# Block maxima of the second product's weight units: one strided f32 maximum on VectorE in place of ScalarE magnitudes and a bf16 tree

## The chip, the cores and the metric

The kernel runs on all 8 cores of one Trainium2 chip. Each core computes one batch element of 4096 tokens by 1024 channels, with its own copy of all weights, and no core talks to another. The metric is the device time in microseconds of the slowest core.

## The reference, cut to what matters

```python
xn = layernorm(x)
s  = attn(xn)                       # FFT over chunks of 64, attention on the low
                                    # frequencies, gated causal convolution on the high ones
h  = block_quant(xn) @ block_quant(w_fc).T + b_fc        # 1024 -> 4096
y  = block_quant(gelu(h)) @ block_quant(w_proj).T + b_proj   # 4096 -> 1024
out = x + s * silu(y)

def block_quant(v):                 # blocks of 32 along the last dim
    amax  = max(|v|) over the block
    scale = 2 ** (floor(log2(max(amax, 2**-126))) - 3)
    return round(v / scale) * scale
```

Both weight matrices are quantized in blocks of 32 along the dimension that the product sums over. `w_proj` is the second product's weight; its blocks are what the change is about.

## The kernel before, in words

**Stages.** A core runs through four of them. First the mixing stage: LayerNorm statistics, the Fourier matmuls, convolution, its pointwise product and the gate, in four groups. Then the attention on the low frequencies, eight batches `b`, one for each half of the complex input and pair of heads. Then the output projection and the first quantized tokens. Last the feed-forward stage, 16 tiles of 256 tokens, which takes two thirds of the time.

**The weight units.** All through the first two stages the weights are quantized beside the other work, in 32 units of 128 by 2048 f32 values (1 MB each). `SEQ` gives the order: units 0 to 15 in time are pieces of `w_fc`, units 16 to 31 are pieces of `w_proj`. SyncE loads unit `n` into one of two staging slots of `wst` (`load_wu`, L495/L496), once `v_wfree` says that unit `n-2` has been read for the last time, and stores the result `wq` to DRAM (`store_wu`, L504). Between these it loads the stored `w_fc` back as `WfcT` (L420), 2 MB at a time.

**The three parts of a unit on VectorE (DVE).** `dve_w(e, j)` issues part `j % 3` of unit `j // 3`. Part 0 finds the 64 block maxima, part 1 turns them into scales and multiplies the staged f32 weights into int16 (L1013 or L1028, and frees the slot by `v_wfree`), part 2 multiplies back into bf16 (L1031). In the `w_fc` units the 32 members of a block lie side by side, and part 0 is one f32 reduction with the absolute value taken on the way (L993). In the `w_proj` units the slot is laid out as 32 rows `j` of 64 columns `n`, and the 32 members of a block stand 64 elements (256 bytes) apart. There ScalarE (ACT) first writes the magnitudes of the whole unit as bf16 (`act_wab`, L1443 to L1448, into `wab` for even units and the `g32` buffer, "g" in the trace, for odd ones). DVE waits for that (`s_wab`) and takes a tree of maxima over halves: four operations of L999 with 1024, 512, 256 and 128 results and one of L1001 with 64. Its part 1 works on bf16 scales (L1005, L1008, L1009, L1013).

**The order by hand.** Every engine has one written order and waits by semaphores in it. On DVE units 16, 17 and 18 run right after the last product of the mixing stage; then the K and V evacuations; then 19, 20 and part 0 of 21; then `dve_max` of batch 0. In the eight batches each turn is `dve_max(b+1)` (row maxima of the scores, L1235, L1236, L1238), `dve_norm(b)` (L1247, L1250) and four parts of weight units, 64+4b to 67+4b. On ACT, `pre` and `mid` place the magnitudes of units 22 to 31 among the attention work: `pre` ahead of the copy of the transposed probabilities `PT` (L1404), `mid` between the exponentials (`act_exp`, L1393, L1395) and `act_ot`. `dve_norm(b)` waits for TensorE's product P·V of the batch (L691 to L695), and that product waits for the `PT` copy.

**What follows the last unit.** The token buffer `xa_t` of the feed-forward stage lies over the weight staging buffers, so its first load (`load_x(0)`, L511) stands behind the last units in SyncE's order; then ACT normalizes (L1490), DVE quantizes (`dve_xq`, L1041 to L1050), and TensorE can start the first product.

Of the kernel before, what the change touches and what calls it, by code (L numbers as in the profile page):

```python
# [9 lines left out]
BF16 = mybir.dt.bfloat16  # L10
I32 = mybir.dt.int32
I16 = mybir.dt.int16
AF = mybir.ActivationFunctionType
# [16 lines left out]
RS_KH = float(257 << 7)  # L30

ABS_SC = 1.0 - 2.0 ** -9
TINY = 1e-37
# [46 lines left out]
def build_program():  # L80
# [35 lines left out]
    def sem(name):  # L116
        return es.enter_context(nc.semaphore("s_" + name))
# [17 lines left out]
    hg_st = [sem("hg_st0"), sem("hg_st1")]  # L135
    lo_st = sem("lo_st")
    hm_ld = sem("hm_ld")
    s_wab = sem("s_wab")
    v_wab = sem("v_wab")
    v_gm = sem("v_gm")  # L140
    v_one = sem("v_one")
    v_dw = sem("v_dw")
# [12 lines left out]
    v_ghl = sem("v_ghl")  # L155
# [20 lines left out]
    wst_ld = [sem("wst_ld0"), sem("wst_ld1")]  # L176
    wq_st = [sem("wq_st0"), sem("wq_st1")]
    wf_ld = [sem("wf_ld%d" % k) for k in range(4)]
    wp_ld = sem("wp_ld")
    v_wfree = sem("v_wfree")  # L180
# [26 lines left out]
    def sb(name, shape, dtype, stack):  # L207
        return stack.enter_context(nc.sbuf_tensor(name, list(shape), dtype))
# [65 lines left out]
    g32 = sb("g32", (128, D), F32, esM)  # L274
# [10 lines left out]
    wab = sb("wab", (128, 2048), BF16, esM)  # L285
# [4 lines left out]
    wrs = sb("wrs", (128, 64), I32, esM)  # L290
    wsc = sb("wsc", (128, 64), BF16, esM)
    wa16 = sb("wa16", (128, 64), BF16, esM)
# [50 lines left out]
    def wstage(n):  # L343
        return wst.ap()[:, 2048 * (n % 2):2048 * (n % 2) + 2048]

    def wqs(n):
        return wq.ap()[:, 2048 * (n % 2):2048 * (n % 2) + 2048]


    def wabs(n):  # L350
        return g32.ap().bitcast(BF16) if n % 2 else wab.ap()

    def wsrc(u):
        if u >= 16:
# [8 lines left out]
    def blk3(ap):  # L363
        return ap.rearrange("p (nb k) -> p nb k", k=32)
# [4 lines left out]
    def tok3(ap, w):  # L369
        return ap.rearrange("p (t k) -> p t k", k=w)  # L370
# [602 lines left out]
    def dve_w(e, j):  # L973
        n, part = j // 3, j % 3
        if n >= NSEQ:
            return
        u = SEQ[n]
        st = wstage(n)
        wi = wqs(n).bitcast(I16)
        rs = wrs.ap().bitcast(F32)  # L980
        wr16 = wrs.ap().bitcast(BF16)[:, 0:64]
        if u >= 16:
            red = st.rearrange("p (b k) -> p b k", k=32)
            src, dsti, dst = red, blk3(wi), blk3(wqs(n))
            scb = wsc.ap().unsqueeze(2).broadcast_to([128, 64, 32])
            rsb = rs.unsqueeze(2).broadcast_to([128, 64, 32])
        else:
            red = st.rearrange("p (j n) -> p n j", n=64)
            src, dsti, dst = tok3(st, 64), tok3(wi, 64), tok3(wqs(n), 64)
            scb = wsc.ap().unsqueeze(1).broadcast_to([128, 32, 64])  # L990
        if part == 0 and u >= 16:
            e.wait_ge(wst_ld[n % 2], 16 * (n // 2 + 1))
            e.tensor_reduce(wam.ap(), red, axis=AX.X, op=AluOpType.max,  # L993
                            apply_absolute_value=True)
        elif part == 0:
            e.wait_ge(s_wab, n - 15)
            a = wabs(n)
            for w in (1024, 512, 256, 128):
                e.tensor_tensor(a[:, 0:w], a[:, 0:w], a[:, w:2 * w], op=AluOpType.max)  # L999
                e.drain()  # L1000
            e.scalar_tensor_tensor(wa16.ap(), a[:, 0:64], TINY, a[:, 64:128],  # L1001
                                   op0=AluOpType.max, op1=AluOpType.max).then_inc(v_wab, 1)
        elif part == 1 and u < 16:
            e.drain()
            e.tensor_scalar(wa16.ap().bitcast(I16), wa16.ap().bitcast(I16), 0x7F80, None,  # L1005
                            op0=AluOpType.bitwise_and)
            e.drain()
            e.tensor_scalar_mul(wsc.ap(), wa16.ap(), 0.125)  # L1008
            e.tensor_scalar(wr16.bitcast(I16), wa16.ap().bitcast(I16), -1.0, RS_KH,  # L1009
                            op0=AluOpType.mult, op1=AluOpType.add)  # L1010
            e.drain()
            e.wait_ge(wq_st[n % 2], 16 * (n // 2))
            e.tensor_tensor(dsti, src, wr16.unsqueeze(1).broadcast_to([128, 32, 64]),  # L1013
                            op=AluOpType.mult).then_inc(v_wfree, 1)
        elif part == 1:
            e.drain()
            e.tensor_scalar_max(wam.ap(), wam.ap(), TINY)
            e.drain()
            e.tensor_scalar(wam.ap().bitcast(I32), wam.ap().bitcast(I32), EXPMASK, None,
                            op0=AluOpType.bitwise_and)  # L1020
            e.drain()
            e.tensor_scalar_mul(wsc.ap(), wam.ap(), 0.125)
            e.tensor_scalar(wrs.ap(), wam.ap().bitcast(I32), -1.0, RS_K,
                            op0=AluOpType.mult, op1=AluOpType.add)
            e.drain()
            if n >= 2:
                e.wait_ge(wq_st[n % 2], 16 * (n // 2))
            e.tensor_tensor(dsti, src, rsb, op=AluOpType.mult).then_inc(v_wfree, 1)  # L1028
        else:
            e.drain()  # L1030
            e.tensor_tensor(dst, dsti, scb, op=AluOpType.mult).then_inc(v_wq, 1)  # L1031
# [407 lines left out]
        e.copy(gbc.ap()[0:116, :], psB.ap()[0:116, 1024:2048]).then_inc(s_gbc, 1)  # L1439


    def act_wab(e, n):
        e.wait_ge(wst_ld[n % 2], 16 * (n // 2 + 1))  # L1443
        if n >= 18:
            e.wait_ge(v_wab, n - 17)
        if n == 17:
            e.wait_ge(v_ghl, 4)
        e.activation(wabs(n), wstage(n), AF.Abs, scale=ABS_SC).then_inc(s_wab, 1)  # L1448


    def act_gate(e, g):
        e.wait_ge(t_gate, g + 1)
        if g >= 1:
# [77 lines left out]
    def scalar_program(e):  # L1531
        act_xnb(e, 0)
        for n in range(8):
            if n + 1 < 8:
                act_xnb(e, n + 1)
            act_ev(e, n)
            if n == 0:
                e.wait_ge(cst_ld, 16 * NCST)
                e.activation(alpha_th.ap(), alpha_t.ap(), AF.Tanh, scale=0.5).then_inc(s_al, 1)
            if n >= 4:  # L1540
                for j in range(KS):
                    c = n + 8 * (j + KS)
                    last = e.activation(dwdg_ap(1, j, n), I128b.ap(), AF.Copy,
                                        scale=dw_t.ap()[:, c:c + 1])
                last.then_inc(s_dw, 1)
        for g in range(4):
            for z in range(16):
                act_conv(e, g, z)
                if z == 6 and g < 3:
                    act_xnb(e, 8 * g + 8)  # L1550
                    act_xnb(e, 8 * g + 9)
                if z == 9 and g >= 1:
                    act_gate(e, g)
                if z == 13:
                    act_wev(e, 4 * g)
            if g == 0:
                act_gate(e, 0)
            for q in range(4):
                k = 4 * g + q
                n = 8 * g + 8 + 2 * q  # L1560
                act_gbc(e, k)
                if g < 3:
                    act_ev(e, n)
                    if q < 3:
                        act_xnb(e, n + 2)
                if q == 3:
                    act_wev(e, 4 * g + 3)
                if g < 3:
                    act_ev(e, n + 1)
                    if q < 3:  # L1570
                        act_xnb(e, n + 3)
                if q < 2:
                    act_wev(e, 4 * g + 1 + q)
        act_wab(e, 16)
        act_wab(e, 17)
        for i in range(8):
            e.wait_ge(t_q, i + 1)
            e.copy(QT.ap()[:, 512 * i:512 * i + 512], bankA(i % 4)).then_inc(s_q, 1)
            if i == 4:
                act_wab(e, 18)  # L1580
        for n in (19, 20, 21):
            act_wab(e, n)
        act_exp(e, 0)
        pre = {0: 22, 1: 23, 2: 24, 4: 27, 5: 28, 7: 31}
        mid = {2: 25, 3: 26, 5: 29, 6: 30}
        for b in range(8):
            if b in pre:
                act_wab(e, pre[b])
            act_pt(e, b)
            if b + 1 < 8:  # L1590
                act_exp(e, b + 1)
            if b in mid:
                act_wab(e, mid[b])
            act_ot(e, b)
        act_xn(e, 0)
        e.wait_ge(v_al, 1)
        for mt in range(4):
            if mt == 2:
                act_xn(e, 1)
            if mt == 3:  # L1600
                act_xev(e, 0)
            e.wait_ge(t_op, mt + 1)
            e.activation(Lo.ap()[:, D * mt:D * mt + D],
                         psA.ap()[:, 1024 * (mt % 2):1024 * (mt % 2) + 1024], AF.Copy,
                         scale=alpha_sg.ap()[:, 0:1]).then_inc(s_lo, 1)
        act_xev(e, 1)
        act_ffn(e)
# [76 lines left out]
```

## Time and profile before

| what | value |
|---|---|
| median of 3 runs | 1505.72 us (1505.34 to 1521.84) |
| the profiled execution | 1502.89 us |
| span of its slowest core, core 5 | 1501.3 us |
| spans of the 8 cores | 1488.7 to 1501.3 us |
| busy: TensorE 1286.0, DVE 1018.6, ACT 681.3 | of 1501.3 us |

The span runs from the first to the last instruction of a core; the time is the device's own. In the rows below, a timeline row gives start, duration, engine, line, operation and operands; brackets at its end give the idle time of the engine ahead of it and what ended that. An engine's durations overlap a little from one instruction to the next, so a pitch from start to start is what an instruction costs its engine.

### The profile page before, as it was taken

The numbers are of one execution on the slowest core, as the hardware profiler recorded it, in microseconds if no ns is written. First come the engines' busy times: TensorE is split into PE (matmuls) and PEld (weight loads), VectorE is DVE, ScalarE is ACT, GpSimd is POOL, SyncE is SP. The second block draws the span as 40 slices with busy tenths as digits, with TensorE's granted clock in tenths as the row PEclk, the third lists the DMA queues.
The fourth block names the chain that finished last, engine by engine and source line by source line (L and its number), as shares of the span: only waits on it lengthen the run. The fifth ranks groups of instructions, "written<-read, shape, count | busy, mean of one in ns | idle before, by whom it ended". The sixth has DMA issues, their size and how long they took to land.

```text
span 1501.3 us, 24798 instructions; the slowest of 8 cores (1488.7 to 1501.3 us)
## 1 busy us (share of the span) xinstructions
PE 1286.0 (86%) x8592; PEld 828.5 (55%) x8592; DVE 1018.6 (68%) x1418; ACT 681.3 (45%) x1308; POOL 52.6 (4%) x91
## 2 busy tenths in 40 slices
PE   2879898975454779999999999999999999999976
PEld 1445555542232567757657567566576675665732
DVE  6488767658587347676775775866767757667563
ACT  6455556423554455426446255264363462542600
POOL 3300101000000000000000000000000000000000
PEclk9989999997555989999999999999999999999988
DMA  8975755966584560112121121121211211211202
GB/s 199 218 206 170 201 169 181 180 176 209 198 280 141 163 222 15 52 62 79 34 87 52 54 92 44 58 85 37 77 58 49 92 43 57 85 50 50 71 25 80
DMA packets 49032, 165.21 MB, mean 110 GB/s; under 512 B 6413, under 2 KB 8526, under 8 KB 44814
## 3 DMA queue, kind: packets, MB, share of 16 engines
q1 hardware_dynamic: 37214, 136.11, 27.8%
q0 software_dynamic: 11696, 27.53, 8.8%
q8 instruction: 70, 1.15, 0.3%
q14 instruction: 52, 0.43, 0.1%
HBM read 132.94 MB, written 42.21 MB: 117 GB/s over the span
## 4 chain that ended last, share of the span: by engine, by line
PE 43%; DVE 15%; ACT 11%; DVEq 10%; DMA 9%; issue 9%; ACTq 0%; POOL 0%; another core or an unknown queue 0%; SPq 0%; POOLq 0%
PE psB L911 28%; ACT h_t L1474 6%; PE psA L893 5%; DMA gow<-gwT 3%; DMA hg_s<-Hg 3%; PE psA L752 2%; DVE hq_t L1083 2%; ACT ab_t L1485 2%; DVEq L1118 2%; PE psB L781 2%; DVEq L1113 1%; DVEq L1194 1%; DVE wq L1013 1%; PE psB L928 1%; DVEq L1106 1%
## 5 line engine op out<-in xcount | busy, mean ns | idle before, releaser
L893 PE MATMUL psA<-xqT_t,WfcT 128*128 128x256 bf16 x4096 | 460.0, 274 | 8.3 <-ACT xqT_t L1464 4.9
L893 PEld LDWEIGHTS psA<-xqT_t,WfcT 128*128 128x128 bf16 x4096 | 403.1, 98 | 67.3 <-issue 9.0
L911 PE MATMUL psB<-WpjT,hq_t 128*128 128x512 bf16 x1920 | 421.7, 379 | 8.9 <-DVE th_t L1116 8.8
L911 PEld LDWEIGHTS psB<-WpjT,hq_t 128*128 128x128 bf16 x1920 | 185.8, 98 | 228.8 <-issue 12.4
L1474 ACT ACTIVATE h_t<-psA,bfc_t 128x256 f32<-128x256 f32 x512 | 215.4, 484 | 50.8 <-PE psA L893 44.6
L1061 DVE TENSOR_TENSOR acc_t<-acc_t,ab_t 128x512 bf16<-128x512 bf16 x224 | 95.3, 425 | 151.7 <-ACT ab_t L1485 134.5
L1083 DVE TENSOR_TENSOR hq_t<-h_t,rsb_t 128x2048 int16<-128x2048 f32 x64 | 146.6, 2291 | 74.8 <-PE psB L911 72.4
L1485 ACT ACTIVATE ab_t<-h_t 128x512 bf16<-128x512 f32 x256 | 163.6, 645 | 5.3 <-DVE acc_t L1061 5.3
L1497 ACT ACTIVATE th_t<-psB 128x1024 f32<-128x1024 f32 x32 | 32.8, 1024 | 229.7 <-DVE psB L1099 216.9
L1490 ACT ACTIVATE xa_t<-xa_t,nmr_t,rstd_t 128x1024 f32<-128x1024 f32 x32 | 39.6, 1238 | 153.8 <-DMA xa_t<-x 153.8
L1464 ACT CAST xqT_t<-psA 128x512 bf16<-128x512 f32 x56 | 30.1, 589 | 123.3 <-PE psA L873 123.3
L1087 DVE TENSOR_TENSOR hq_t<-hq_t,scb_t 128x2048 bf16<-128x2048 int16 x64 | 78.4, 1225 | 6.2 <-issue 0.4
L781 PE MATMUL psB<-pwi_sb,Hbi 128*116 128x512 bf16 x256 | 61.5, 396 | 4.4 <-DMA pwi_sb<-pwiT 4.4
L781 PE MATMUL psA<-pwr_sb,Hbr 128*116 128x512 bf16 x256 | 59.6, 387 | 2.7 <-DVE Hg L1264 2.7
L1031 DVE TENSOR_TENSOR wq<-wq,wsc 128x2048 bf16<-128x2048 int16 x32 | 56.3, 1759 | 3.1
L594 PE MATMUL psB<-Fp_sb,xnb_t 128*128 128x128 bf16 x256 | 23.1, 243 | 34.4 <-ACT xnb_t L1368 27.9
L781 PEld LDWEIGHTS psB<-pwi_sb,Hbi 128*116 128x116 bf16 x256 | 34.3, 138 | 25.9 <-issue 8.1
L993 DVE TENSOR_REDUCE wam<-wst 128x64 f32<-128x2048 f32 x16 | 36.5, 2281 | 17.7 <-DMA wst<-wfcP 17.7
L781 PEld LDWEIGHTS psA<-pwr_sb,Hbr 128*116 128x116 bf16 x256 | 34.1, 134 | 25.9 <-issue 6.4
L752 PE MATMUL psA<-cp_i,dwdg 128*128 128x448 bf16 (+6 forms) x224 | 42.4, 343 | 6.1 <-ACT Hbr L1429 4.5
L752 PE MATMUL psA<-cp_r,dwdg 128*128 128x464 bf16 (+6 forms) x224 | 44.1, 360 | 3.1 <-ACT XlTb L1385 3.1
L1041 DVE TENSOR_REDUCE am<-xa_t 128x32 f32<-128x1024 f32 x32 | 38.8, 1213 | 9.9 <-ACT xa_t L1490 9.9
(148 smaller groups left out, 1336.5 us busy)
## 6 DMA issues: line engine op xcount, KB each, us to landing
xt<-x SPq DMA_DIRECT2D x32, 512.0 KB, 7.4
wst<-wfcP SPq DMA_DIRECT2D x16, 1024.0 KB, 9.6
wst<-wpjP SPq DMA_DIRECT2D x16, 1024.0 KB, 6.7
xa_t<-x SPq DMA_DIRECT2D x32, 512.0 KB, 4.1
x_t<-x SPq DMA_DIRECT2D x32, 512.0 KB, 3.8
out<-x_t SPq DMA_DIRECT2D x32, 512.0 KB, 2.6
wfc_s<-wq SPq DMA_DIRECT2D x16, 512.0 KB, 8.4
wpj_s<-wq SPq DMA_DIRECT2D x16, 512.0 KB, 6.3
```

The source lines that it names most:

```text
L752: last = e.matmul(dst[:, :, s:L], dwdg_ap(comp, KS - 1 - s, dblk), src[:, :, 0:L - s], start=(s == 0), stop=(s == KS - 1))
L781: last = e.matmul(ps[:, 512 * hf:512 * hf + 512], hb.ap()[:, c0:c0 + 116], pw.ap()[:, D * d + 512 * hf:D * d + 512 * hf + 512], start=(d = ...
L893: last = e.matmul(psA.ap()[:, 512 * (q % 4) + TT * r: 512 * (q % 4) + TT * r + TT], WfcT.ap()[:, 1024 * t + 128 * s:1024 * t + 128 * s + 128],
L911: last = e.matmul(bankB(2 * a + nh), hq_t.ap()[:, TT * t + 128 * a:TT * t + 128 * a + 128], wp4[:, 8 * nh:8 * nh + 8, t, :], start=(t == 0 ...
L1031: e.tensor_tensor(dst, dsti, scb, op=AluOpType.mult).then_inc(v_wq, 1)
L1041: e.tensor_reduce(am32.ap(), blk3(xa_t.ap()), axis=AX.X, op=AluOpType.max, apply_absolute_value=True)
L1061: e.tensor_tensor(acc_t.ap(), abp(m - 1) if q == 1 else acc_t.ap(), abp(m), op=AluOpType.max).then_inc(v_ab, 1)
L1083: e.tensor_tensor(tok3(hi, TT), tok3(h_t.ap()[:, sl], TT), rsb_t.ap().unsqueeze(1).broadcast_to([128, 8, TT]), op=AluOpType.mult).then_inc ...
L1087: e.tensor_tensor(tok3(hq_t.ap()[:, sl], TT), tok3(hi, TT), scb_t.ap().unsqueeze(1).broadcast_to([128, 8, TT]), op=AluOpType.mult).then_in ...
L1474: last = e.activation(h_t.ap()[:, TT * t:TT * t + TT], psA.ap()[:, 512 * (q % 4) + TT * r: 512 * (q % 4) + TT * r + TT], AF.Gelu, bias=bfc ...
L1485: e.activation(abp(m), h_t.ap()[:, 512 * q:512 * q + 512], AF.Abs, scale=ABS_SC).then_inc(s_ab, 1)
L1490: e.activation(xa_t.ap(), xa_t.ap(), AF.Identity, bias=nmr_t.ap()[:, n:n + 1], scale=rstd_t.ap()[:, n:n + 1]).then_inc(s_xn, 1)
```

## The change

Part 0 of the `w_proj` units becomes the same single f32 reduction that the `w_fc` units have, now over a view whose innermost step is 64 elements; it waits for the load of the unit itself (`wst_ld`) instead of `s_wab`. Part 1 of these units uses the f32 scale operations of the first product (four small operations instead of three) and multiplies by an f32 scale, broadcast over the 32 rows. Part 2 stays. `act_wab` goes with its 16 calls on ACT, and with it the semaphores `s_wab` and `v_wab`; the buffers `wab` and `wa16` stay allocated.

```diff
@@ dve_w
+            rsb = rs.unsqueeze(1).broadcast_to([128, 32, 64])
-        if part == 0 and u >= 16:
+        if part == 0:
             e.wait_ge(wst_ld[n % 2], 16 * (n // 2 + 1))
             e.tensor_reduce(wam.ap(), red, axis=AX.X, op=AluOpType.max,
                             apply_absolute_value=True)
-        elif part == 0:
-            e.wait_ge(s_wab, n - 15)
-            a = wabs(n)
-            for w in (1024, 512, 256, 128):
-                e.tensor_tensor(a[:, 0:w], a[:, 0:w], a[:, w:2 * w], op=AluOpType.max)
-                e.drain()
-            e.scalar_tensor_tensor(wa16.ap(), a[:, 0:64], TINY, a[:, 64:128],
-                                   op0=AluOpType.max, op1=AluOpType.max).then_inc(v_wab, 1)
-        elif part == 1 and u < 16:
...
@@ ACT
-    def act_wab(e, n):
-        e.wait_ge(wst_ld[n % 2], 16 * (n // 2 + 1))
-        if n >= 18:
-            e.wait_ge(v_wab, n - 17)
-        if n == 17:
-            e.wait_ge(v_ghl, 4)
-        e.activation(wabs(n), wstage(n), AF.Abs, scale=ABS_SC).then_inc(s_wab, 1)
@@ scalar_program
-        act_wab(e, 16)
-        act_wab(e, 17)
...
-            if i == 4:
-                act_wab(e, 18)
-        for n in (19, 20, 21):
-            act_wab(e, n)
         act_exp(e, 0)
-        pre = {0: 22, 1: 23, 2: 24, 4: 27, 5: 28, 7: 31}
-        mid = {2: 25, 3: 26, 5: 29, 6: 30}
         for b in range(8):
-            if b in pre:
-                act_wab(e, pre[b])
             act_pt(e, b)
...
```

On DVE, in the turn of batch 1 (the second half of part 1 of unit 22, the maxima of batch 2, the norm of batch 1, part 2 of unit 22, parts 0 and 1 of unit 23), the order before is:

```order
L1013 TENSOR_TENSOR wq<-wst,wrs 128x2048 [waits s_wq_st0]
L1235 TENSOR_REDUCE mx<-psA 128x4 [waits s_t_sc]
L1236 TENSOR_REDUCE mx<-psA 128x4
L1238 TENSOR_SCALAR nb<-mx 128x8
L1247 RECIPROCAL rc<-psB 128x4 [waits s_t_pv,s_t_ot]
L1247 RECIPROCAL rc<-psB 128x4
L1250 TENSOR_TENSOR Ob<-psB,rc 128x256 x2
L1031 TENSOR_TENSOR wq<-wq,wsc 128x2048
L999 TENSOR_TENSOR g<-g 128x1024 [waits s_s_wab]
L999 TENSOR_TENSOR g<-g 128x512
L999 TENSOR_TENSOR g<-g 128x256
L999 TENSOR_TENSOR g<-g 128x128
```

The same place in the changed kernel, whose line numbers are lower from `dve_w` on:

```order
L1002 TENSOR_TENSOR wq<-wst,wrs 128x2048 [waits s_wq_st0]
L1209 TENSOR_REDUCE mx<-psA 128x4 [waits s_t_sc]
L1210 TENSOR_REDUCE mx<-psA 128x4
L1212 TENSOR_SCALAR nb<-mx 128x8
L1221 RECIPROCAL rc<-psB 128x4 [waits s_t_pv,s_t_ot]
L1221 RECIPROCAL rc<-psB 128x4
L1224 TENSOR_TENSOR Ob<-psB,rc 128x256 x2
L1005 TENSOR_TENSOR wq<-wq,wsc 128x2048
L987 TENSOR_REDUCE wam<-wst 128x64 [waits s_wst_ld1]
L991 TENSOR_SCALAR wam<-wam 128x64
L993 TENSOR_SCALAR wam<-wam 128x64
```

Nothing has moved against the attention work; five tree operations have become one, and its wait is for the load.

On ACT, from the last exponentials on (batch 6's `mid` unit 30, then batch 7's `pre` unit 31 ahead of the last `PT` copy), the order before is:

```order
L1393 ACTIVATE Pex<-psA,nb 128x128
L1395 ACTIVATE Pex<-psA,nb 128x256
L1448 ACTIVATE wab<-wst 128x2048 [waits s_wst_ld0,s_v_wab]
L1414 COPY qwA_sb<-psB 128x2x4x32 [waits s_t_ot]
L1414 COPY qwA_sb<-psB 128x2x4x32
L1448 ACTIVATE g<-wst 128x2048 [waits s_wst_ld1,s_v_wab]
L1404 COPY PT<-psB 128x1536 [waits s_t_tr,s_t_pv]
```

and after the change:

```order
L1367 ACTIVATE Pex<-psA,nb 128x128
L1369 ACTIVATE Pex<-psA,nb 128x256
L1388 COPY qwA_sb<-psB 128x2x4x32 [waits s_t_ot]
L1388 COPY qwA_sb<-psB 128x2x4x32
L1378 COPY PT<-psB 128x1536 [waits s_t_tr,s_t_pv]
```

The `PT` copy no longer stands behind an operation that waits for the load of a weight unit.

## Rows read from the trace of the kernel before

**Rows 1.** The page, part 1: busy us of each engine, share of the span, instructions.

```profile
PE 1286.0 (86%) x8592; PEld 828.5 (55%) x8592; DVE 1018.6 (68%) x1418; ACT 681.3 (45%) x1308; POOL 52.6 (4%) x91
```

**Rows 2.** Windows, core 5: stretch, length, busy of each engine, clock, DMA share, GB/s.

```profile
332.50:374.00 41.50, 23.87 (x128) 12.38 (x128) 35.42 (x64) 12.22 (x13) 0.52 (x1) 0.81 0.62 192
374.00:489.40 115.40, 55.52 (x361) 32.30 (x362) 84.93 (x162) 55.96 (x99) 0.00 (x0) 0.51 0.63 204
489.40:511.60 22.20, 13.60 (x92) 7.29 (x90) 8.80 (x15) 8.54 (x10) 0.00 (x0) 0.92 0.34 104
511.60:1501.00 989.40, 933.58 (x6448) 621.43 (x6448) 660.30 (x803) 432.58 (x891) 2.98 (x4) 0.98 0.21 69
```

**Rows 3.** Waits of DVE from 333 to 490 us: total us, times, longest.

```profile
DVE rc L1247 <- PE psB L695: 11.2, 3, 4.6
DVE mx L1235 <- PE psA L662: 9.7, 1, 9.7
...
DVE g L999 <- ACT g L1448: 1.1, 1, 1.1
DVE wab L999 <- ACT wab L1448: 0.8, 1, 0.8
```

**Rows 4.** Timeline of ACT at the PT copy of batch 1.

```profile
399.48 1.91 ACT L1448 ACTIVATE g<-wst 128x2048 bf16<-128x2048 f32 x1 [8.37 <-DMA wst<-wpjP]
401.29 1.42 ACT L1404 COPY PT<-psB 128x1536 bf16<-128x1536 bf16 x1
```

**Rows 5.** Timeline of DVE, unit 16 and the start of unit 17.

```profile
333.66 1.85 DVE L999 TENSOR_TENSOR wab<-wab 128x1024 bf16<-128x1024 bf16 x4
...
335.90 0.18 DVE L1005 TENSOR_SCALAR wa<-wa 128x64 int16<-128x64 int16 x1
...
336.57 2.29 DVE L1013 TENSOR_TENSOR wq<-wst,wrs 128x2048 int16<-128x2048 f32 x1
...
340.09 1.85 DVE L999 TENSOR_TENSOR g<-g 128x1024 bf16<-128x1024 bf16 x4
```

**Rows 6.** Groups of DVE by form, whole span: busy us, mean ns, idle before.

```profile
L1031 DVE TENSOR_TENSOR wq<-wq,wsc 128x2048 bf16<-128x2048 int16 x32 | 56.3, 1759 | 3.1
...
L1013 DVE TENSOR_TENSOR wq<-wst,wrs 128x2048 int16<-128x2048 f32 x16 | 36.7, 2292 | 2.3
L1028 DVE TENSOR_TENSOR wq<-wst,wrs 128x2048 int16<-128x2048 f32 x16 | 36.7, 2292 | 2.3 <-issue 0.3
L993 DVE TENSOR_REDUCE wam<-wst 128x64 f32<-128x2048 f32 x16 | 36.5, 2281 | 17.7 <-DMA wst<-wfcP 17.7
```

**Rows 7.** The same view, only 333 to 490 us: units 16 to 31.

```profile
L1031 DVE TENSOR_TENSOR wq<-wq,wsc 128x2048 bf16<-128x2048 int16 x16 | 19.6, 1225 | 1.6
```

**Rows 8.** Timeline of DVE: f32 scales of unit 15, first token reduction.

```profile
320.16 0.20 DVE L1017 TENSOR_SCALAR wam<-wam 128x64 f32<-128x64 f32 x1
...
321.14 2.29 DVE L1028 TENSOR_TENSOR wq<-wst,wrs 128x2048 int16<-128x2048 f32 x1
...
495.48 1.22 DVE L1041 TENSOR_REDUCE am<-xa_t 128x32 f32<-128x1024 f32 x1 [6.07 <-ACT xa_t L1490]
496.77 0.18 DVE L961 TENSOR_SCALAR am<-am 128x32 f32<-128x32 f32 x1
```

**Rows 9.** Timeline of DVE: a copy of 128 elements whose source steps by 8 bytes.

```profile
124.75 0.22 DVE L1222 COPY GmT<-XlTb 128x128 bf16<-128x128 bf16 x1
```

**Rows 10.** Timeline of ACT: the table load ahead of the first exponential.

```profile
376.16 1.28 ACT L1393 ACT_TABLE_LOAD   x1 [4.32 <-DVE nb L1238]
```

**Rows 11.** Timeline of DVE: one turn of maxima and norm, without a wait in it.

```profile
412.76 0.68 DVE L1235 TENSOR_REDUCE mx<-psA 128x4 f32<-128x512 f32 x1
...
416.07 1.86 DVE L999 TENSOR_TENSOR wab<-wab 128x1024 bf16<-128x1024 bf16 x4 [0.16 <-issue]
```

**Rows 12.** Timeline of SyncE: the load of unit 24.

```profile
398.51 0.33 SPq L496 DMA_DIRECT2D wst<-wpjP  x1
```

**Rows 13.** Timeline of ACT: the first reader of unit 24.

```profile
409.81 1.91 ACT L1448 ACTIVATE wab<-wst 128x2048 bf16<-128x2048 f32 x1 [3.29 <-DMA wst<-wpjP]
```

More of the change, by code:

```diff
@@ L137, in build_program @@
     hm_ld = sem("hm_ld")
-    s_wab = sem("s_wab")
-    v_wab = sem("v_wab")
     v_gm = sem("v_gm")
@@ L347, in wqs @@
         return wq.ap()[:, 2048 * (n % 2):2048 * (n % 2) + 2048]
-    def wabs(n):
-        return g32.ap().bitcast(BF16) if n % 2 else wab.ap()
     def wsrc(u):
@@ L980, in dve_w @@
         rs = wrs.ap().bitcast(F32)
-        wr16 = wrs.ap().bitcast(BF16)[:, 0:64]
         if u >= 16:
@@ L994, in dve_w @@
                             apply_absolute_value=True)
-        elif part == 0:
-            e.wait_ge(s_wab, n - 15)
-            a = wabs(n)
-            for w in (1024, 512, 256, 128):
-                e.tensor_tensor(a[:, 0:w], a[:, 0:w], a[:, w:2 * w], op=AluOpType.max)
-                e.drain()
-            e.scalar_tensor_tensor(wa16.ap(), a[:, 0:64], TINY, a[:, 64:128],
-                                   op0=AluOpType.max, op1=AluOpType.max).then_inc(v_wab, 1)
-        elif part == 1 and u < 16:
[L1004 to L1014, printed above, removed]
         elif part == 1:
@@ L1591, in scalar_program @@
                 act_exp(e, b + 1)
-            if b in mid:
-                act_wab(e, mid[b])
             act_ot(e, b)
```

## The prediction

> **What bounds the kernel now.** The page comes first: TensorE is busy for most of the span, DVE for two thirds [rows 1]. That average says nothing of the place of the change, so the second view is the table by stretches [rows 2]. The weight units with the tree run from 332.5 to 489.4 us. There the picture turns: TensorE is busy 23.87 of 41.50 and then 55.52 of 115.40 us at half clock, ACT 12.22 and 55.96, while DVE has 35.42 and 84.93. The third view, who waited for whom on DVE in this stretch [rows 3], shows that DVE hardly waits: 11.2 us at three places for TensorE's P·V product, 9.7 us once for scores, 1.1 and 0.8 us for ACT's magnitudes. The rest of what is missing to the length are drains and write-outs between dependent operations, which cost DVE as surely as busy time. So DVE's queue sets the end of this stretch, and what comes after hangs on that end: the first token's load, normalization and quantization stand in series behind the last unit (DVE then waits 6.07 us for ACT's normalized tokens) [rows 8], and the 989 us of the feed-forward stage follow [rows 2]. I take a microsecond added to DVE's queue between 332.5 and 489.4 us for a microsecond of the kernel.
>
> The 11.2 us need a reason. At batch 1 ACT sat 8.37 us until the load of weight unit 23 landed, wrote its magnitudes in 1.91 us, and only then copied PT [rows 4]. P·V needs that copy, and DVE's norm needs P·V. So these three waits come from ACT's written order: the PT copy stands behind an operation that needs a DMA. They are a cost of the tree that its own rows do not show.
>
> **The change part by part.** Costs are pitches from start to start.
>
> Part 0 before: from the first tree operation to the first scale operation, 335.90 - 333.66 = 2.24 us [rows 5]. Part 0 after: one reduction of price c and the drain behind it. The drain is read from a reduction followed by its scale operation: 496.77 - 495.48 - 1.22 = 0.07 us [rows 8].
>
> Part 1 before: scales up to the multiplication, 336.57 - 335.90 = 0.67 us [rows 5]. After: four f32 operations, 321.14 - 320.16 = 0.98 us [rows 8], so +0.31 us. The multiplication itself costs the same: 2292 ns with bf16 scales (L1013) and 2292 ns with f32 scales (L1028) [rows 6]. Part 2 is untouched: its scales are again bf16, broadcast over the outer dimension, and it keeps 1225 ns [rows 7].
>
> The price c is not in the trace. Every f32 stream that DVE reads there has its members side by side; the new one jumps 256 bytes at each element. The bounds:
> - Low end 2.28 us: the same reduction of the same 2048 elements with neighbours adjacent [rows 6]. From 2048 and 1024 elements the pace is (2281 - 1220)/1024 = 1.04 ns an element and the fixed part 0.16 us [rows 6, 8]. For this end speaks a copy whose source steps by 8 bytes: 128 elements in 0.22 us, where this pace alone would give 0.16 + 0.13 = 0.29 and twice the time an element 0.43 [rows 9]. I see nothing that would make the reduction cheaper.
> - High end 4.40 us: each element takes two slots. By the pace and fixed part above that is 0.16 + 2048 x 2.07 ns = 4.40 us. That an access pattern alone can double a price on this engine is in the trace: part 2 averages 1759 ns over all 32 units and 1225 ns over the last 16, so 2293 ns over the first 16, where only the broadcast of the scales differs [rows 6, 7]. (There it is a faster mode that is lost, which a reduction of f32 has not got, so this row is near in size only.)
>
> I take the high end. The copy of rows 9 steps by 8 bytes only, the new stream by 32 times as much; that so long a step is free nothing in the trace says, and the one pair of rows on a changed access pattern says nearly double. It is a judgement, and the low end stays a full rival.
>
> The Trainium skill speaks to both sides. Advanced Engine Details and Errata, under Memory Cachelines, says that SBUF is read in 16-byte lines, that two hits on a line are needed to hide the latency, and that another line at each access is penalized; by it c lies above 2.28 us, and the sum goes towards the high end. VectorE: DVE Perf Modes, in its walkthrough of the regular mode, counts odd strides among what that mode copes with at one element a cycle; by it c is 2.28 us and the sum is the rival's, below. No row here has such a stride, so the trace agrees with neither over the other.
>
> The sum over 16 units: each gets c + 0.07 - 2.24 + 0.31. At 4.40 that is +2.54, in all +40.6 us; at 2.28 it is +0.42, in all +6.7 us. All 16 lie in DVE's bound stretch.
>
> Off goes: the two waits for magnitudes, 1.1 + 0.8 us, and the three for P·V, 11.2 us [rows 3], together 13.1 us. The 9.7 us stay: the way from the maxima through the exponentials, 12 transposes and the scores has no weight work in it. What is late next once a P·V wait is gone? The next scores: from the row maxima on they take those 9.7 us [rows 3] less the table load of 1.28 us that only the first turn has [rows 10], about 8.4 us. On DVE a unit's pitch is 340.09 - 333.66 = 6.43 us [rows 5], after the change 6.85 or 8.97. Between the maxima of two batches stand the norm (two operations and their drains, 1.2 us of the 3.3 that a turn of maxima and norm takes [rows 11]) and at least one unit and one more part 2 (about 1.15 us, since neighbours overlap a little), 8.0 us at the low price and 10.1 at the high one: 9.2 or 11.3 us, covered by 0.8 us or 2.9. Then the loads, for which DVE now waits itself. The worst row: unit 24's load was issued at 398.51 and its reader started at 409.81 us, 11.3 us [rows 12, 13]. Between the end of part 1 of unit 22 and part 0 of unit 24 DVE has two turns of maxima and norm (416.07 - 412.76 = 3.3 us each [rows 11]), part 2 of unit 22 (1.2) and all of unit 23 (6.9 at the low price, 9.0 at the high one): 14.7 or 16.8 us. Covered by 3.4 us even at the low price. The tightest is unit 21, in front of which no turn stands: DVE has part 2 of unit 19 and unit 20 before it, 8.1 or 10.2 us, and a load that takes all of unit 24's 11.3 us would cost 3.2 or 1.1 us there.
>
> What ACT loses, 16 magnitudes of 1.91 us, gives nothing beyond these waits, since ACT idles half of the stretch [rows 2]. TensorE's order, the DMA issues and their bytes do not change.
>
> Net: 40.6 - 13.1 = +27.5 us. The profiled execution took 1502.89 us, so it would take 1530.4. The median of the runs shown is 1505.72, 2.8 us above that execution; on the median I forecast 1505.7 + 27.5 = 1533.2 us, 1.8% slower. A measurement of this kernel can tell about 2% (30.1 us) from no change, and the forecast lies just inside.
>
> **The rivals.**
> - *The stride costs nothing.* Then DVE gets 6.7 us more work and loses 13.1 us of waits: -6.4 us, 1499.3 us, slightly faster. The place is the PT copy at batches 1, 4 and 7, the price is the freed 11.2 us, and it decides as long as 16 x (c - 2.28) + 6.7 is under 13.1, that is for c under 2.68 us. For it: the 8-byte copies at full pace [rows 9]. Against it: no row has neighbours farther apart than a few elements. Chance 0.30.
> - *Something between*, c about 2.7 to 4.1 us: 0 to +23 us, 1505 to 1529 us. Chance 0.06.
> - *Worse than double*, say three slots, c = 6.5 us: 16 x 2.1 = 34 us on top, 1567 us. Nothing in the trace speaks for it except that the pattern is new. Chance 0.04.
> - *The stride costs double and the waits stay*: P·V is late for another reason (TensorE runs at half clock there), or DVE waits for loads in place of ACT. Then 40.6 us come without the 11.2 us back: +38.7 us, 1544 us. Against it: ACT's 8.37 us for a DMA ahead of the PT copy [rows 4]. Chance 0.04.
>
> **How the numbers follow.** The forecast has 0.56. Its own range is 1528 to 1539 us: what the high end leaves open in the fixed part of an instruction, and the small waits (1.1, 0.8 us and the like) that come and go. The stated range goes from 1497, which takes in most of the first rival, to 1540. Left out are worse than double, the waits that stay, and the edges of the first rival and of the forecast, together some 0.15 to 0.2. Slower by over 2% (above 1535.8): 0.04 + 0.04 and about 0.12 of the forecast's own spread, 0.20. Faster by over 2% needs 30 us, which no case has: 0.01. Within 2%: 0.79.
>
> **What would show it.** The one row that decides is the mean of the reduction over `wst` in the `w_proj` units: 4.4 us and I am right, 2.3 us and the first rival is. Part 1's four small operations should span 0.98 us. DVE's waits for P·V should be gone from the waits of the stretch, ACT's waits for `wst` too, and the wait of 9.7 us should stand. The tree's stretch, to 489.4 us before [rows 2], should end some 27 us later, and the stretch from there to the first product of the feed-forward stage should keep its length of about 22 us, as should the feed-forward stage its 989 us. If DVE shows waits on the load of `wst`, my cover sums are wrong.

## The result, and the profile after

The changed kernel takes 1521.37 us in the median of 12 runs against 1505.74 us for the kernel before, measured with it. The ratio is 1.0096 with a 95% interval of 1.0080 to 1.0113: 14.5 us slower, with 12.0 to 17.0 us inside the interval. (Some executions of every kernel run longer at a lower granted clock; ratios, and the microseconds worked out from them, leave those out, while the medians count all; the two medians alone lie 15.6 us apart, inside the interval too.) The forecast was 27.5 us slower. The direction came as forecast and the waits went and stayed as argued; one price was too high.

The table of windows of the changed kernel for its slowest core, core 2: the stretch of the 16 `w_proj` units, from there to the first product of the feed-forward stage, and that stage. Columns as in [rows 2].

```profile
337.20:507.40 170.20, 81.85 (x501) 45.64 (x502) 150.82 (x177) 42.71 (x97) 0.52 (x1) 0.59 0.57 185
507.40:530.00 22.60, 13.16 (x82) 6.72 (x79) 8.79 (x14) 8.63 (x10) 0.00 (x0) 0.87 0.34 100
530.00:1520.00 990.00, 934.02 (x6447) 621.35 (x6445) 660.27 (x803) 432.77 (x891) 2.99 (x4) 0.98 0.21 69
```

Before, unit 16 started at 333.66 us [rows 5] and the stretch ended at 489.4 us [rows 2]: 155.7 us. Now it is 170.2 us long, 14.5 us more, and DVE is busy for 150.82 of it. The two later stretches keep their lengths within about 1 us: 22.2 and 22.6 us, 989.4 and 990.0 us (the edge at 530.00 was set a little late; the first product stands at 529.58, which makes both stretches ahead of it 22.2 us long).

```profile
529.58 3.78 PE L887 MATMUL psA<-xqT_t,WfcT 128*128 128x256 bf16 x17 [1.53 <-ACT xqT_t L1429]
```

Nearly all of the loss lies where the change was made. The two profiled spans, 1501.3 and 1520.3 us, differ by 19 us. Of the rest, 3.6 us stand ahead of unit 16, in a stage that the change does not touch, and about 1 us in the feed-forward stage. The start of unit 16 varies from core to core: 327.3 to 333.7 us before, 328.5 to 337.2 us now. So these two cores alone would be a weak witness. On all eight cores the stretch took 151.4 to 155.8 us before, 154.0 in the mean, and takes 170.1 to 170.2 us now: 16.2 us more in the mean.

The groups by form on DVE from 320 to 520 us, that is with unit 15, a `w_fc` unit, in each group:

```profile
L987 DVE TENSOR_REDUCE wam<-wst 128x64 f32<-128x2048 f32 x17 | 59.9, 3523 | 0.3 <-issue 0.3
L1002 DVE TENSOR_TENSOR wq<-wst,wrs 128x2048 int16<-128x2048 f32 x17 | 39.0, 2292 | 2.4
L1005 DVE TENSOR_TENSOR wq<-wq,wsc 128x2048 bf16<-128x2048 int16 x17 | 21.9, 1288 | 1.7
```

Unit 15's reduction, with adjacent members, took 2.27 us:

```profile
320.62 2.27 DVE L987 TENSOR_REDUCE wam<-wst 128x64 f32<-128x2048 f32 x1
```

So the 16 strided ones took (59.9 - 2.3)/16 = 3.60 us each. That is neither the 2.28 us of [rows 6] nor the 4.40 us that the forecast took, but 1.58 times the adjacent one. Unit 16 and the start of 17 in the timeline of DVE, to be read against [rows 5]:

```profile
337.23 3.63 DVE L987 TENSOR_REDUCE wam<-wst 128x64 f32<-128x2048 f32 x1
340.94 0.20 DVE L991 TENSOR_SCALAR wam<-wam 128x64 f32<-128x64 f32 x1
...
341.93 2.29 DVE L1002 TENSOR_TENSOR wq<-wst,wrs 128x2048 int16<-128x2048 f32 x1
344.31 1.23 DVE L1005 TENSOR_TENSOR wq<-wq,wsc 128x2048 bf16<-128x2048 int16 x1
345.46 3.65 DVE L987 TENSOR_REDUCE wam<-wst 128x64 f32<-128x2048 f32 x1
```

The pitch of a unit went from 6.43 to 345.46 - 337.23 = 8.23 us. The head of part 1 is 341.93 - 340.94 = 0.99 us, 0.98 forecast.

The waits of DVE from 326 to 515 us, total, times and longest:

```profile
DVE mx L1209 <- PE psA L656: 9.7, 1, 9.7
DVE am L1015 <- ACT xa_t L1455: 5.9, 1, 5.9
DVE Hg L1238 <- PE psB L775: 5.2, 1, 5.2
DVE rc L1221 <- issue: 0.4, 1, 0.4
DVE wam L987 <- issue: 0.3, 2, 0.2
```

Against [rows 3]: the 11.2 us for P·V and the 1.1 and 0.8 us for magnitudes are gone, the 9.7 us for the scores stand, and no wait for a load of `wst` has come. At the PT copy of batch 1, where ACT sat 8.37 us for a load [rows 4], it now waits only 1.30 us, for the transposes; the timeline of ACT:

```profile
403.78 1.44 ACT L1378 COPY PT<-psB 128x1536 bf16<-128x1536 bf16 x1 [1.30 <-PE psB L666]
```

With c = 3.60 us the forecast's own sum reads 16 x (3.60 + 0.07 - 2.24 + 0.31) = 27.8 us, less 13.1 us of waits: +14.7 us, and 14.5 us were measured. That the two agree so closely is partly luck: the interval of the measurement is 5 us wide, and 13.1 us are the waits of one core. Over the eight cores DVE waited 10.3 us for P·V and 1.0 us for magnitudes in the mean, so the mean core should lose 27.8 - 11.3 = 16.5 us, against the 16.2 us above. What is left to show is that the two halves of this sum are each real, and why c is 3.60 us.

### The profile page after: what moved, and what is told of

Its sections match the earlier page's. It is cut to its first block, busy times and chain, and to the rows that moved or that the text cites. A ratio compares the mean times of both kernels' runs of the same rounds, so it can differ in the third digit from the quotient of the medians.

```text
span 1520.3 us, 24655 instructions; the slowest of 8 cores (1509.5 to 1520.3 us)
## 1 busy us (share of the span) xinstructions
PE 1289.3 (85%) x8592; PEld 829.4 (55%) x8592; DVE 1049.8 (69%) x1370; ACT 653.0 (43%) x1292; POOL 52.7 (3%) x91
## 3 DMA queue, kind: packets, MB, share of 16 engines
q1 hardware_dynamic: 37214, 136.11, 27.8%
## 4 chain that ended last, share of the span: by engine, by line
PE 44%; DVE 15%; DVEq 13%; ACT 11%; issue 9%; DMA 7%; SPq 1%; ACTq 0%; another core or an unknown queue 0%; POOL 0%; POOLq 0%
PE psB L905 27%; ACT h_t L1439 6%; PE psA L887 5%; DVEq L990 4%; PE psA L746 3%; DMA gow<-gwT 3%; DVE wq L1002 2%; DVE hq_t L1057 2%; ACT ab_t L1450 2%; DVEq L1092 2%; PE psB L775 2%; DMA hg_s<-Hg 2%; DVEq L1211 2%; DVEq L1087 1%; PE psB L922 1%
## 5 line engine op out<-in xcount | busy, mean ns | idle before, releaser
L905 PEld LDWEIGHTS psB<-WpjT,hq_t 128*128 128x128 bf16 x1920 | 185.6, 98 | 229.3 <-issue 12.8
L987 DVE TENSOR_REDUCE wam<-wst 128x64 f32<-128x2048 f32 x32 | 94.1, 2941 | 17.8 <-DMA wst<-wfcP 17.5
L1061 DVE TENSOR_TENSOR hq_t<-hq_t,scb_t 128x2048 bf16<-128x2048 int16 x64 | 78.4, 1225 | 5.9
L1002 DVE TENSOR_TENSOR wq<-wst,wrs 128x2048 int16<-128x2048 f32 x32 | 73.4, 2292 | 4.7 <-issue 0.4
```

Source lines behind the costliest of these rows:

```text
L905: last = e.matmul(bankB(2 * a + nh), hq_t.ap()[:, TT * t + 128 * a:TT * t + 128 * a + 128], wp4[:, 8 * nh:8 * nh + 8, t, :], start=(t == 0 ...
L1061: e.tensor_tensor(tok3(hq_t.ap()[:, sl], TT), tok3(hi, TT), scb_t.ap().unsqueeze(1).broadcast_to([128, 8, TT]), op=AluOpType.mult).then_in ...
```

## The experiments

Four kernels that alter one thing, and two that time DVE operations by themselves behind the end of the kernel.

**1. Adjacent members in place of strided ones.** The changed kernel, one view altered; the second product's units take maxima over other blocks than the reference.

```diff
-            red = st.rearrange("p (j n) -> p n j", n=64)
+            red = st.rearrange("p (b k) -> p b k", k=32)
```

> The changed kernel with one view altered: the reduction of the second product's units takes 32 adjacent elements for a block in place of 32 elements 64 apart (so these units get the maxima of other blocks; everything else is as in the changed kernel). My theory of the sum: time = before + 16 x (c + 0.07 + 0.31 - 2.24) - 13.1 us of waits. With adjacent members c should be 2.28 us as in the first product's units, so before - 6.4 us, a ratio near 0.996, and no wait of DVE for P.V. Rival A, that the waits which left DVE were worth nothing to the whole: before + 6.7 us, 1.0045. Rival B, that c is high because of what else runs in that stretch and not because of the step: c stays near 3.6 us and the time near the changed kernel's, 1.0096.

Measured: 1495.71 us, ratio 0.9952 (0.9935 to 0.9970) to the kernel before, where 0.9957 is -6.4 us. The group of this reduction in the `w_proj` stretch:

```profile
L987 DVE TENSOR_REDUCE wam<-wst 128x64 f32<-128x2048 f32 x16 | 36.5, 2279 | 0.3 <-issue 0.3
```

No core has a wait of DVE for P·V or for a load of `wst` in this stretch; the wait for the scores is the same as before:

```profile
DVE mx L1209 <- PE psA L656: 9.7, 1, 9.7
```

So with the low price the change would have been a gain of 0.5%. Rival A is out: it wanted 1.0045. Rival B is out too: the same instruction in the same place, with the same neighbours on the other engines, costs 2.28 us. Between this kernel and the changed one lie 1.0096 - 0.9952 = 0.0144, or 21.7 us, against 16 x (3.60 - 2.28) = 21.1 us. The two ratios come from separate sets of executions, each with an interval of about 2.5 us to either side, so the stretch is the closer witness: 170.1 to 170.2 us on the cores of the changed kernel and 148.9 to 149.0 us on those of this one, 21.2 us apart. The price of the step passes into the time in full.

**2. PT copy first.** The kernel before, tree and magnitudes as they were.

```diff
         for b in range(8):
+            act_pt(e, b)
             if b in pre:
                 act_wab(e, pre[b])
-            act_pt(e, b)
```

> The kernel before (tree and magnitudes kept) with only ACT's order altered: in the batches with a magnitude ahead of the PT copy, the PT copy goes first. My theory: the 11.2 us that DVE waits for P.V come from a magnitude that waits for its unit's load ahead of the PT copy. Then these three waits go, at most some 1 us each comes back where the exponentials now stand behind the magnitude, and the time is before - 8 to - 11 us, 0.9925 to 0.995. Rival: P.V is late for TensorE's own reasons (half clock, the scores ahead of it); then the waits and the time stay, 1.000.

Measured: 1494.51 us, ratio 0.9938 (0.9915 to 0.9961), 9.3 us faster than before, 5.9 to 12.8 us inside the interval. The waits of DVE in its stretch, core 4:

```profile
DVE mx L1235 <- PE psA L662: 9.7, 1, 9.7
...
DVE wab L999 <- ACT wab L1448: 1.6, 2, 1.4
DVE g L999 <- ACT g L1448: 1.4, 1, 1.4
```

No P·V wait is left, on this core or any other, and ACT's timeline shows the copy of batch 1 done before ACT sits down to wait for unit 23:

```profile
395.70 1.44 ACT L1404 COPY PT<-psB 128x1536 bf16<-128x1536 bf16 x1 [1.30 <-PE psB L672]
402.52 1.91 ACT L1448 ACTIVATE g<-wst 128x2048 bf16<-128x2048 f32 x1 [5.38 <-DMA wst<-wpjP]
```

The 11.2 us were a matter of ACT's written order, not of TensorE's clock, and they could be had without the change. This version is faster than both kernels.

**3. Magnitudes kept as dead work.** The changed kernel with `act_wab` and all its calls back in their old places; nobody reads what they write.

```diff
         if part == 0:
             e.wait_ge(wst_ld[n % 2], 16 * (n // 2 + 1))
-            e.tensor_reduce(wam.ap(), red, axis=AX.X, op=AluOpType.max,
-                            apply_absolute_value=True)
+            last = e.tensor_reduce(wam.ap(), red, axis=AX.X, op=AluOpType.max,
+                                   apply_absolute_value=True)
+            if u < 16:
+                last.then_inc(v_wab, 1)
         elif part == 1:
+            if u < 16:
+                e.wait_ge(s_wab, n - 15)
             e.drain()
```

> The changed kernel with ACT's 16 magnitudes put back in their old places as dead work: nobody reads them, but part 1 of each unit waits for them, so that the staging slot is not overwritten while ACT reads it. My theory: the PT copies stand behind a load again, so the three P.V waits come back, each about 1.3 us shorter than the 3.6, 3.1 and 4.6 us of before since DVE arrives later with the dearer reduction: about 7 us, so before + 21 to 22 us, 1.014. Rival (the waits have another cause and went for another reason): as the changed kernel, 1.0096.

Measured: 1522.88 us, ratio 1.0129 (1.0102 to 1.0156), 0.0033 or 5 us above the changed kernel. The wait is back in the waits of DVE, core 3, and the timeline of ACT has the load ahead of the PT copy of batch 1 again:

```profile
DVE rc L1230 <- PE psB L694: 4.7, 3, 2.5
```

```profile
406.08 1.91 ACT L1431 ACTIVATE g<-wst 128x2048 bf16<-128x2048 f32 x1 [8.58 <-DMA wst<-wpjP]
407.90 1.42 ACT L1387 COPY PT<-psB 128x1536 bf16<-128x1536 bf16 x1
```

The same three places as before on this core, 4.7 us where I had expected about 7; the reckoning of how much of each is left was too coarse. The interval of this ratio overlaps that of the changed kernel, so the time alone would not decide; the traces do. P·V waits of 2.5 to 5.2 us stand on all eight cores, 4.1 us in the mean, where the changed kernel has none, and the stretch is 4.8 us longer than there.

**4. The f32 scales alone.** The kernel before with tree and magnitudes; the tree's last operation writes f32 and part 1 is the one of the changed kernel.

```diff
-            e.scalar_tensor_tensor(wa16.ap(), a[:, 0:64], TINY, a[:, 64:128],
+            e.scalar_tensor_tensor(wam.ap(), a[:, 0:64], TINY, a[:, 64:128],
...
-        elif part == 1 and u < 16:
...
```

> One part of the change alone: the tree and ACT's magnitudes stay, the tree's last operation writes f32, and part 1 of the second product's units uses the first product's four f32 operations and the f32 scale. My sum gives +0.31 us for each of 16 units, 5.0 us, 1.0033, less what of it falls into the three P.V waits. In those waits DVE has slack: the two magnitudes ahead of batches 1 and 4 hang on a load that DVE itself frees, so they move along with DVE and hide little; I expect 1.002 to 1.0035. Rival: the small operations cost nothing since the engine overlaps them: 1.000, and then the whole of the change's price is the reduction.

Measured: 1504.06 us against 1499.52 us, ratio 1.0034 (1.0012 to 1.0056), about 5 us, but with 1.8 to 8.4 us inside the interval. The timeline of DVE, core 6, shows the head of part 1 at 337.63 - 336.65 = 0.98 us:

```profile
336.65 0.20 DVE L1005 TENSOR_SCALAR wam<-wam 128x64 f32<-128x64 f32 x1
...
337.63 2.29 DVE L1016 TENSOR_TENSOR wq<-wst,wrs 128x2048 int16<-128x2048 f32 x1
```

So a unit does get 0.31 us more work on DVE: four small operations in place of three, of about 0.20 us in place of 0.18. Not all of it shows in the time here. The stretch is 3.2 us longer than in the kernel before, in the mean of the cores, and not 5.0; the waits for P·V are 8.4 us in place of 10.3 and have taken up the rest, as the expectation allowed. In the changed kernel, which has no such waits, the whole 5.0 us count.

**The stretch in all six kernels.** From the start of unit 16's maxima to the end of unit 31 on DVE, over the eight cores of each profiled execution:

| kernel | stretch, us | mean | DVE's waits for P·V in it, mean |
|---|---|---|---|
| before | 151.4 to 155.8 | 154.0 | 10.3 |
| changed | 170.1 to 170.2 | 170.2 | none |
| 1, adjacent members | 148.9 to 149.0 | 149.0 | none |
| 2, PT copy first | 143.7 to 145.8 | 144.5 | none |
| 3, magnitudes as dead work | 173.6 to 176.1 | 175.0 | 4.1 |
| 4, f32 scales alone | 155.9 to 159.7 | 157.1 | 8.4 |

**5. Timed operations behind the end.** Thirteen reductions and some other operations, twice, when nothing else runs. They were written in a helper, so the timeline puts them into one row.

> The kernel before with a row of timed operations on DVE appended after its last one, when nothing else runs: f32 reductions of 64 blocks of 32 members with steps of 1, 2, 3, 4, 8, 16, 32, 64 elements between members, step 64 without the absolute value, steps 65, 68, 128 and 256, then a f32 maximum of two tensors and a f32 copy with one source at step 64 and the same with adjacent elements, then bf16 reductions at step 1 and 64. If the step beyond 16 bytes is the cause, steps 1, 2 (and 3) cost 2.28 us and all from 4 elements on cost about 3.6 us, odd distances too, and the other operations also grow with step 64. If it is a collision of distances that are powers of two, steps 65 and 68 fall back to 2.28 us. If it is traffic of ACT and the DMA engines beside it, all steps cost 2.28 us here. If the number of passes of the outer dimensions matters, the price changes between steps 4 and 64 smoothly. The whole takes some 80 us more than before; its time says nothing else.

```profile
1495.94 44.77 DVE L1187 TENSOR_REDUCE xa_t<-h_t 128x64 f32<-128x2048 f32 x13
1540.78 3.63 DVE L1203 TENSOR_TENSOR h_t<-h_t 128x2048 f32<-128x2048 f32 x1
1544.48 2.29 DVE L1205 TENSOR_TENSOR h_t<-h_t 128x2048 f32<-128x2048 f32 x1
1546.85 1.89 DVE L1207 COPY h_t<-h_t 128x2048 f32<-128x2048 f32 x1
1548.81 1.23 DVE L1209 COPY h_t<-h_t 128x2048 f32<-128x2048 f32 x1
```

Thirteen at 2.28 us would be 30 us. The second pass, 60 us later, took 44.76 us. So the price is there with all other engines at rest, and traffic is not its cause. It is not the reduction's own either: a maximum of two tensors goes from 2.29 to 3.63 us when one source has step 64, and a copy from 1.23 to 1.89 us. That strided copy is still cheaper than the adjacent reduction, so what a strided element costs depends on the operation; what the three have in common is a factor of 1.54 to 1.59. Which steps cost what stays unseen in a merged row.

**6. The same, one line each.**

> The same idea as the first probe, each timed operation on a line of its own, behind the last operation of the kernel before: f32 reductions of 2048 elements (2016 at step 3, 1920 at step 6) with steps of 1, 2, 3, 4, 6, 8, 16, 32, 64 elements, step 64 without the absolute value, steps 65, 68, 128, 256, step 64 with 1024 elements only, then bf16 reductions with steps 1, 4, 8 and 64, then a f32 maximum of two tensors with one source at step 64 and with both adjacent. If the price is per access to another 16 bytes, steps 1 and 2 cost 2.28 us, step 3 something between, every step from 4 elements on about 3.6 us whatever the distance, 1024 elements about 1.88 us (0.16 us and 1.68 ns an element), and in bf16, with half the size, steps 1 and 4 cost 2.28 us and step 8 and 64 about 3.6 us. If distance itself counts, steps 4 to 64 rise one by one; if powers of two collide, 65 and 68 are cheap.

The timeline of DVE, core 7. In order of time the f32 steps are 1, 2, 3, 4, 6, 8, 16, 32, 64, 64 without the absolute value, 65, 68, 128 and 256 (step 3 has 2016 elements and step 6 has 1920), then 64 with 1024 elements; then bf16 with steps 1, 4, 8 and 64:

```profile
1493.04 2.29 DVE L1185 TENSOR_REDUCE xa_t<-h_t 128x64 f32<-128x2048 f32 x1
1495.40 2.29 DVE L1187 TENSOR_REDUCE xa_t<-h_t 128x64 f32<-128x2048 f32 x1
1497.76 2.81 DVE L1189 TENSOR_REDUCE xa_t<-h_t 128x63 f32<-128x2016 f32 x1
1500.65 3.74 DVE L1191 TENSOR_REDUCE xa_t<-h_t 128x64 f32<-128x2048 f32 x1
1504.46 3.52 DVE L1193 TENSOR_REDUCE xa_t<-h_t 128x60 f32<-128x1920 f32 x1
1508.05 3.81 DVE L1195 TENSOR_REDUCE xa_t<-h_t 128x64 f32<-128x2048 f32 x1
1511.94 3.57 DVE L1197 TENSOR_REDUCE xa_t<-h_t 128x64 f32<-128x2048 f32 x1
1515.57 3.57 DVE L1199 TENSOR_REDUCE xa_t<-h_t 128x64 f32<-128x2048 f32 x1
1519.22 3.57 DVE L1201 TENSOR_REDUCE xa_t<-h_t 128x64 f32<-128x2048 f32 x1
1522.87 3.57 DVE L1203 TENSOR_REDUCE xa_t<-h_t 128x64 f32<-128x2048 f32 x1
1526.51 3.79 DVE L1205 TENSOR_REDUCE xa_t<-h_t 128x64 f32<-128x2048 f32 x1
1530.37 3.74 DVE L1207 TENSOR_REDUCE xa_t<-h_t 128x64 f32<-128x2048 f32 x1
1534.19 3.57 DVE L1209 TENSOR_REDUCE xa_t<-h_t 128x64 f32<-128x2048 f32 x1
1537.84 3.57 DVE L1211 TENSOR_REDUCE xa_t<-h_t 128x64 f32<-128x2048 f32 x1
1541.48 1.86 DVE L1213 TENSOR_REDUCE xa_t<-h_t 128x64 f32<-128x1024 f32 x1
1543.42 2.29 DVE L1215 TENSOR_REDUCE xa_t<-hq_t 128x64 f32<-128x2048 bf16 x1
1545.78 2.29 DVE L1217 TENSOR_REDUCE xa_t<-hq_t 128x64 f32<-128x2048 bf16 x1
1548.14 3.73 DVE L1219 TENSOR_REDUCE xa_t<-hq_t 128x64 f32<-128x2048 bf16 x1
1551.95 3.57 DVE L1221 TENSOR_REDUCE xa_t<-hq_t 128x64 f32<-128x2048 bf16 x1
```

Three things are to be seen. The price rises between 8 bytes and 16: f32 at step 2 costs 2.29, at step 4 3.74 us; bf16, half as wide, still costs 2.29 us at step 4 and 3.73 at step 8. Beyond that the price does not grow with the distance: 16, 64 and 256 elements all take 3.57 us. And powers of two do not collide: 65 is no cheaper than 64.

Step 3, 12 bytes, lies between at 2.81 us. Suppose that two reads in a row which fall into one aligned piece of 16 bytes have the low price, and a read that is alone in its piece the high one. At step 3 half of the reads are of each kind. That would give 2016 x 1.04 ns + 0.16 us for the adjacent price, 2.26, and about half of the surcharge of 1.28 us: 2.9 us, an estimate close to the 2.81. So the rows agree with a surcharge on a read that is alone in its 16 bytes; in this reduction such a read costs (3.57 - 1.86)/1024 = 1.67 ns an element against 1.04 ns. The absolute value costs nothing: 3.57 us with it and without.

## Why the prediction was right or wrong

**DVE's queue bounds the stretch, and its microseconds are the kernel's.** Right. The 1.32 us a unit by which experiment 1 and the changed kernel differ, 21.1 us in all, came out as 21.2 us of the stretch and 21.7 us of the time. It holds where DVE has no wait to take up the addition: of the 5.0 us of experiment 4 the stretch shows 3.2.

**The price of the strided reduction.** Here the prediction failed in size: the term c of the sum. I took the high end of 4.40 us, two slots an element, because "the one pair of rows on a changed access pattern says nearly double", which I had myself called near in size only: there the broadcast of the scales differs, 1225 against 2293 ns, and not the step of a long stream. The term measured 3.60 us, so the work added over 16 units is 27.8 us and not 40.6. The price lay in the case "something between", to which I gave 0.06 and 1505 to 1529 us, and the measured time lies below the forecast's own 1528 to 1539 us. Both named cases were whole numbers of slots; nothing in the trace asked for that. That the sign came out right needed only c above 2.68 us; for that the rows gave no measured reason, only a judgement that so long a step would not be free, and to that extent the direction was luck. One row did read f32 elements far apart, contrary to what the prediction says of the rows: the reciprocals L1247 take 4 elements from `psB` 65 apart. Four elements are too few to show a pace.

**The two rules.** Experiment 6 shows a surcharge that is in part there at 12 bytes and in full from 16 bytes on, a factor of 1.57 (3.57 over 2.28 us). By Advanced Engine Details and Errata of the Trainium skill, under Memory Cachelines, SBUF is read in lines of 16 bytes and two hits are needed for full pace; the trace agrees, in both data types. VectorE: DVE Perf Modes of the Trainium skill, in its walkthrough of the regular mode, counts odd strides among what that mode copes with at one element a cycle; for steps of 16 bytes and more the measurement says otherwise, 1.67 ns an element against 1.04 ns.

**The f32 scales, +0.31 us a unit.** Right: the head of part 1 spans 0.99 us in the changed kernel and 0.98 in experiment 4, against 0.67 before. The ratio of experiment 4, 1.0034, is too wide to check the size.

**The waits that go, 13.1 us.** Right. They are missing from the waits of the changed kernel; experiment 2 takes the P·V waits away with the tree in place and gains 9.3 us (9.4 in the stretch), with 3.0 us of waits for magnitudes left on its slowest core (1.9 before); experiment 3 brings 4.7 us of them back. The 13.1 us are those of core 5; in the mean of the cores 11.3 us went. The rival that they stay is out.

**The covers.** Right: no wait for scores beyond the 9.7 us, none for a load of `wst`, in the changed kernel and in experiment 1, where the cover is thinner. At unit 21, which I had called the tightest, nothing shows.

**The first rival, "the stride costs nothing".** Its condition was false, its arithmetic was not: experiment 1 made the condition true and measured 0.9952 where the rival's sum says 0.9957. The break-even of c = 2.68 us follows from the same sum; no run stands near it.

## What to carry to other kernels

When an operation with an unseen access pattern decides the sum, the honest range is all between the bounds: a price need not be one slot or two. A reduction over a strided view cost DVE the same as one over adjacent elements at steps of up to 8 bytes, and 1.57 times as much or a little more from 16 bytes on; a tree over contiguous halves goes around that, here with another engine writing the magnitudes for it. And look at what stands ahead of a short operation that others wait for, in the order of an engine that looks idle: moving the PT copy ahead of an operation that waits for a load gave 0.6% with one call moved. And a price tested alone can hide in waits that the whole change removes: read it from the stretch too, not from the time only.

## What the runs showed of the hardware that was not expected

The step between 8 and 16 bytes and its size in a reduction, 1.67 ns an element against 1.04 ns. A maximum of two tensors and a copy, one source of each at step 64, rise by nearly the same factor, 3.63 over 2.29 and 1.89 over 1.23 us.

Beside it, some steps cost a little more than others, and the rows sort by bytes. Every step that is a multiple of 64 bytes took 3.57 us: 16, 32, 64, 128 and 256 elements in f32 and 64 in bf16. Every other step from 16 bytes on took more: 4, 8, 65 and 68 elements in f32 3.74 to 3.81 us, step 6 with 1920 elements 3.52 us (by 1.67 ns an element it would be 3.37, an estimate), and 8 in bf16 3.73 us. Why is open.

In the kernel itself, with other engines at work, the same reduction took 3.56 to 3.65 us on core 2, little over the 3.57 us with the other engines at rest.
